# Gathering all twenty field pairs of a recommendation kernel's first group in one free run

**Trace summary.** How to read it: one execution, slowest core, us unless ns; L and a number is a source line. 1 busy time by engine, 2 the same in 40 slices (tenths; PEclk the granted TensorE clock), 3 DMA queues, 4 the chain that set the end, 5 groups by cost and what they waited for, 6 DMA issues and landing times.

```text
span 1232.7 us, 46027 instructions
## 1 busy us (share of the span) xinstructions
PE 1150.4 (93%) x17808; PEld 408.5 (33%) x17808; DVE 981.5 (80%) x855; ACT 871.7 (71%) x6749; POOL 621.0 (50%) x676
## 2 busy tenths in 40 slices
PE   1567999999999999999999999999999999999999
PEld 0212333333333333333333333333333333333333
DVE  0368899999866679999967679999985768999970
ACT  0076788774656679888946677998945677998961
POOL 6774666655565555555556645554545554520000
PEclk9779999999999999999999999999999999999999
DMA  4222223323312223233223123232331313221200
GB/s 173 48 49 60 65 69 85 88 64 87 86 44 65 64 45 97 60 97 86 64 63 87 42 61 85 63 85 62 85 84 41 85 40 84 63 77 45 82 8 0
DMA packets 34752, 84.45 MB, mean 69 GB/s; under 512 B 12196, under 2 KB 12708, under 8 KB 34408
## 3 DMA queue, kind: packets, MB, share of 16 engines
q1 hardware_dynamic: 14048, 60.50, 15.9%
q0 software_dynamic: 20480, 21.01, 8.7%
q10 hardware_dynamic: 8, 0.01, 0.0%
HBM read 81.47 MB, written 0.01 MB: 66 GB/s over the span
## 4 chain that ended last, share of the span: by engine, by line
PE 58%; ACT 15%; DVE 11%; issue 11%; POOL 4%; DMA 1%; DVEq 0%; ACTq 0%
PE Ups L631 24%; ACT PB L484 14%; PE Zps L651 12%; PE Ups L627 10%; PE Ups L672 8%; DVE P L571 6%; DVE PB L562 4%; POOL VN L466 2%; PE Ups L679 2%; PE Ups L613 2%; DVE zB L546 1%; POOL stage L466 1%; DMA stage<-tbl,idx 1%; PE Ups L685 1%; ACT V L496 1%
## 5 line engine op out<-in xcount | busy, mean ns | idle before, releaser
L484 ACT ACTIVATE PB<-PB 128x64 f32<-128x64 f32 x3312 | 793.1, 243 | 140.9 <-DVE PB L562 139.6
L571 DVE TENSOR_TENSOR P<-Ups,V 128x1024 f32<-128x1024 f32 x544 | 648.3, 1216 | 158.5 <-PE Ups L631 155.3
L466 POOL DMA_INDIRECT stage<-tbl,idx x512 | 483.2, 944 | 380.9 <-PE Ups L631 173.1
L484 ACT ACTIVATION_READ_ACCUMULATOR PB<-PB 128x1 f32 x3312 | 627.4, 189 | 0.0
L631 PE MATMUL Ups<-V,wf 64*32 64x512 f32 x8704 | 569.0, 598 | 35.2 <-DVE P L571 13.2
L562 DVE TENSOR_TENSOR PB<-Ups,VN 128x1024 f32<-128x1024 f32 x256 | 310.9, 1216 | 55.5 <-PE Ups L627 42.3
L651 PE MATMUL Zps<-P,sel 64*32 64x512 f32 x4352 | 291.9, 591 | 0.5 <-DVE P L571 0.5
L627 PE MATMUL Ups<-wf,V 64*32 64x512 f32 x4096 | 276.2, 599 | 2.5 <-DVE PB L562 1.0
L631 PEld LDWEIGHTS Ups<-V,wf 64*32 64x32 f32 x8704 | 154.8, 107 | 335.7 <-issue 168.9
L466 POOL DMA_INDIRECT VN<-tbl,idx x128 | 120.9, 945 | 91.2 <-PE Ups L631 39.1
L651 PEld LDWEIGHTS Zps<-P,sel 64*32 64x32 f32 x4352 | 83.7, 107 | 143.2 <-issue 134.4
(11 more groups left out here) (21 smaller groups left out, 71.3 us busy)
## 6 DMA issues: line engine op xcount, KB each, us to landing
wf<-w_units SPq DMA_DIRECT2D x88, 640.0 KB
stage<-tbl,idx POOLq DMA_INDIRECT x512
VN<-tbl,idx POOLq DMA_INDIRECT x128, 2.5
w1s<-w SPq DMA_DIRECT2D x1, 1792.0 KB
w2s<-w SPq DMA_DIRECT2D x1, 512.0 KB
idx<-ids SPq DMA_DIRECT2D x1, 320.0 KB, 3.0
z<-dense_t SPq DMA_DIRECT2D x4, 32.0 KB
y<-z ACTq DMA_DIRECT2D x4, 2.0 KB
```

The lines of the kernel that those rows point to most:

```text
L466: pool.indirect_dma_start(out=natural_rows(m, t)[:, D * f:D * f + D], out_offset=None, in_=tables[field][:, :], in_offset=bass.IndirectOff ...
L484: last = act.activation(p, p, ACT.Copy, accum_out=zB[:, t, at:at + 1])
L571: dve.tensor_tensor(P[:, A_INDEX[n] % P_SLOTS, :, :rows], Ups[:, slot, :, :rows], v, ALU.mult).then_inc(mul_done, 1)
```

**Timings so far.**

- time, median of 3: 1234.23 us (1233.9 to 1235.77)
- the profiled execution's own time: 1234.46 us, span 1232.7 us
- PE busy: 1150.4 us (93%)
- DVE busy: 981.5 us (80%)
- ACT busy: 871.7 us (71%)
- POOL busy: 621.0 us (50%)

**Reference program.**

```python
e = jnp.stack([tbl_f[ids[:, f]] for f in range(40)], axis=1)      # (2048, 40, 64)
i_idx, j_idx = np.triu_indices(40, k=1)
viW = jnp.einsum('bpd,pde->bpe', e[:, i_idx, :], W)               # W: (780, 64, 64)
z = jnp.einsum('bpe,bpe->bp', viW, e[:, j_idx, :])                # (2048, 780)
h = jnp.concatenate([z, dense_ctx], axis=1)
h = jnp.maximum(h @ W_top1 + b_top1, 0.0)                         # 512
h = jnp.maximum(h @ W_top2 + b_top2, 0.0)                         # 256
y = h @ W_top3                                                    # (2048, 1)
```

**Modification.** The first group's twenty pairs are all gathered before any gather is tied to a TensorE step, and no pair of the run has a pause in front of it. Both numbers enter `schedule()` as well, so the places of the transposes in TensorE's order, and the steps that the second group's gathers are tied to, are worked out anew. A gather still waits for its `stage` slot to be transposed (`tr_before`).

```diff
-RUN_PAIRS, QUIET_PAIRS = 10, 4
+RUN_PAIRS, QUIET_PAIRS = 20, 20
 MLP_APART = 10
```

**After the run.** The edit hardly moved the run time (-0.43%).

| | before | after |
|---|---|---|
| time, median | 1235.55 us (1233.9 to 1237.37, 10 runs) | 1229.78 us (1228.46 to 1232.18, 9 runs) |
| ratio | | 0.9957, 95% interval 0.9947 to 0.9967 |
| the profiled execution's own time | 1234.46 us | 1231.75 us |

The kernel became faster by 0.43%, some 5.3 us of 1235.55 (the ratio compares means; the two medians differ by 5.8 us).

A forecast was written before the change was run, and what follows sets the result against it. The kernel was taken as bound by arriving embedding rows until about 66 us; 1.0 us of pauses, about 1.5 of copy waits and 0.5 of the late pair, less a little, took 2.7 off 1234.2: 1231.5 us, range 1226.0 to 1235.8.

The forecast's parts named there:

- Pauses, 1.0 us: First group's start: two 0.55 us pause memsets precede the pair TensorE awaits at 66.52 us; dropping them saves 1.0 us.
- A pair that lands just in time near 133 us, 0.5 us: Tied gathers idled 8.71 us before the one at 115.55 us; untying saves perhaps 0.5 us at a pair near 133 us.
- About 1.5 of the 4.3 us of copy waits: TensorE, 68 to 240 us: earlier transposes save about 1.5 of 4.3 us that main matmuls wait for ScalarE's copy.
- Most of GpSimd's earliness ends as slack: GpSimd finishes the first group some 35 us sooner, but TensorE is busy 19.25 of 20 us at 200 to 220.
- The other side: copies ahead of row sums on ScalarE, 5 us more: Moved transposes put nine 0.56 us copies ahead of ScalarE's row sums: about 1239 us; chance of slower by over 0.2%: 0.15.

The follow-up runs named there:

- the full earliness: Kernel before without pauses, first group's gathers untied, its pairs 11 to 20 transposed 4 to 26 TensorE steps earlier, later groups as before: 1229.12 us, ratio 0.9954.

**Why the prediction was right, and which term was too small.**

The main cause of the gain is the place of the transposes of pairs 11 to 20 in TensorE's order, and in the traces above all that of the 11th, 12th and 13th pairs. In the kernel before, these three transposes stood directly ahead of the first matmuls that use the pair, so that TensorE waited 1.03, 1.33 and 1.22 us for ScalarE's copy. The other seven had no such wait, and what moving them gave was not measured apart. With pairs counted as landed earlier, the plan moves the transposes 4 to 26 steps forward, and other matmuls fill the copy's time. Dropping the pauses and untying the gathers, with the transposes at their old places, took 1233.30 us (ratio 0.9991); moving the first group's transposes on top of that took 1229.12 us (0.9954), against 1229.78 us (0.9957) for the whole change.

- **The kernel gets faster, 1231.5 us with a range from 1226.0 to 1235.8.** It took 1229.78 us, in the range, in the direction that was forecast. The forecast gain was 2.7 us and the measured one about 5.3, twice as much. The time looks closer than the gain by luck: the forecast starts from 1234.2 us, the median of three, and the median of ten is 1235.55.
- **Pauses, 1.0 us.** It fits. Two pauses lay ahead of the pair that TensorE waited for at 66.52 us; after the change those transposes start at 65.36 us. Without the pauses alone the kernel took 1234.39 us, ratio 0.9991, about 1.1 us less, in an interval from 0.9983 to 1.0000.
- **A pair that lands just in time near 133 us, 0.5 us.** Not seen. Untying the gathers on top of dropping the pauses left the ratio at 0.9991, and the profiled spans differ by 0.2 us; the intervals are too wide to exclude 0.5 us. In the profile before there was no such wait to remove: the transposes at 133.00 us start without one, and from 68 to 240 us TensorE never waits for rows.
- **About 1.5 of the 4.3 us of copy waits.** This is the term that was mis-sized. The mechanism was right, but the prediction credited only about a third of these waits and gave no reason for the cut. Of the 4.3 us, 0.77 us belongs to the sixth pair, whose transposes stay where they were; 3.6 us could go, and they did. With the transposes moved, and everything else equal, the copy waits in that stretch went from 3.7 us to none. About 1 us came back as a wait on VectorE at 139.11 us, but from 128 to 240 us even the waits on VectorE fell, from 2.2 to 1.7 us; why is not shown. TensorE was busy 99.22 instead of 94.93 us from 140 to 240 us, and the profiled span fell by 4.4 us, from 1231.0 to 1226.6 us. The rows that would have said so were already in the profile before: from 140 to 180 us TensorE was busy 37.37 of 40 us, and two of the copy waits, 1.33 and 1.22 us, are 2.55 of the 2.63 us that are missing. Nothing else held TensorE there.
- **Most of GpSimd's earliness ends as slack.** Right. The first group's gathers end some 40 us sooner, and by themselves they bought nothing that the times show. They made the earlier transposes possible, but transposes only four steps early, with the same gathers, took 1229.67 us, as good as the full earliness within the intervals.
- **The other side: copies ahead of row sums on ScalarE, 5 us more.** It did not come. The waits on the "b" products are 11.5 us with the transposes moved and 11.2 without.
- **The later groups.** The prediction left them out, and the change moves their transposes by 11 to 25 steps and their gathers with them. The gain without that is 0.9954, with it 0.9957: no difference within the intervals.

Why the two profiles of before and after differ by only 2.7 us: in the profile after, the granted clock fell for some 10 us from about 103 us on, where it had not fallen before, and that execution lost time there. The 29th multiply of VectorE ends 0.7 us earlier than before, at 103.5 us, and the 46th 2.5 us later, although TensorE's order is the same up to the 46th. In the profile with the first group's transposes moved the clock did not fall there, and its span is 3.4 us shorter than that of the whole change.

**What to carry to other kernels.**

Where one engine works through a fixed order, look for a step whose product must go through another engine before the next step can use it, and put at least as much other work between the two as that round takes: here four steps of 0.86 us covered a transpose and a copy, but for 0.16 us behind one of the three pairs. Making the input land earlier pays only if the order then uses it, so separate the two in an experiment before crediting either. To price a gap, look at the stretch in which it lies: if such gaps are nearly all that the engine is idle there, as here with 2.55 of 2.63 us, count them in full, and not a third of them.

**What was not expected of the hardware.**

TensorE's granted clock falls in the start phase at moments that differ from one execution to the next. The runs with the transposes four steps early and with the full earliness have the same TensorE order up to the 11th pair's transposes, at about 128 us, and yet the mean granted clock from 100 to 120 us was 0.91 in one and 1.00 in the other. In the profiled execution of the changed kernel, by 5 us (columns as in the stretches above):

```profile
100.00:105.00 5.00, 2.24 (x32) 0.23 (x16) 3.49 (x4) 4.76 (x40) 3.78 (x4) 0.79 0.14 28
105.00:110.00 5.00, 4.23 (x44) 1.66 (x44) 3.64 (x4) 0.59 (x1) 3.77 (x4) 0.50 0.12 26
110.00:115.00 5.00, 5.00 (x80) 1.52 (x71) 2.63 (x3) 0.99 (x9) 3.78 (x4) 0.69 0.58 161
```

From 100 to 105 us, where the clock fell, TensorE was busy 2.24 us; for the whole of the next 5 us the clock stood at 0.50, its lower level of 1.2 GHz. The busy time alone doesn't tell when it falls, for in the profile before TensorE was busy almost the same there, and the clock stayed at its upper level of 2.4 GHz:

```profile
100.00:105.00 5.00, 2.26 (x48) 0.42 (x32) 3.46 (x4) 5.00 (x43) 3.78 (x5) 1.00 0.14 26
```

While it was low, the sixteen matmuls of a unit took 1.96 us (at 107.28 us) and the four transposes of a pair 1.11 us (at 105.41 us); at the upper level they took 1.09 and 0.66 us. What such a fall costs one execution, the 3.2 us between the 29th and the 46th multiply, is as large as the effects studied here, so a profile can hide a gain that the times show.

The free run slows neither the gathers nor VectorE's multiplies. From 43 to 204 us every gather took 940 to 957 ns beside the multiplies, and the "a" and "d" ones took 1210 to 1225 ns from 60 to 240 us, against 1209 to 1226 ns before, where the gathers were spaced. The Trainium skill's page "SBUF — State Buffer", in its section "Who interferes with whom", says that a VectorE instruction with at most one SBUF input, outside the two-port modes, does not contend with GpSimd. These multiplies read one input from PSUM, and the trace agrees, by the durations above.
